# A gated recurrence on one core: both products of candidate and gate ahead of the high parts, two input terms ahead of the candidate product

## The chip, the cores and the metric

The kernel runs on one core of a Trainium2 chip. Such a core has engines with a queue each: TensorE (PE; its weight loads are shown apart as PEld), VectorE (DVE), ScalarE (ACT), GpSimd (POOL) and SyncE (SP), which issues the DMAs. Each engine works through its own instructions in order and waits on semaphores for the others. The metric is the device time of one execution in microseconds, the median over several runs.

## The reference

The layer has four parts. First a gated recurrence over 64 steps (64 sequences, width 256), then causal attention with one head of 64, a softmax weighting over the batch, and a mixture of eight experts of which two count per token. The change touches the recurrence alone:

```python
def step(h, xs):
    xzt, xrt, xht = xs                       # seq @ W_z, seq @ W_r, seq @ W
    z = sigmoid(xzt + h @ U_z + vz)          # v.: the condition's projection plus bias
    r = sigmoid(xrt + h @ U_r + vr)
    hh = tanh(xht + r * h @ U + vh)
    h_new = (1.0 - z) * h + z * hh
    return (h_new, h_new)
x = x + attention(scan(step, h0, xs))
x = x + experts(weighted(cond_1024, x))
```

## The kernel before

Everything of the recurrence lies transposed: features on 128 partitions, in two halves (`k` or `m` = 0, 1; `KC` is 2), and the 64 sequences along the free dimension. So each matrix of 256 x 256 is four products of 128 x 128 weights by 64 columns.

*The state* is kept as `h64` in float32 (scaled by 64) and, for the products with `U_r` and `U_z`, as a pair of half-precision parts: `h_high`, the rounded state, and `h_low`, the rest. The weights `u_rz` have two such parts as well. The candidate's product with `u_cand` is in float32.

*The input terms.* The products of the inputs with `W_r`, `W_z` and `W` are not made ahead of the scan. They are added into the same PSUM banks as the state's products, four steps of 64 sequences at a time (256 columns each). For four steps there are 36 such matmuls: six blocks of gate and half, two halves of the inner dimension, and three products of high and low parts. A step issues `FILL` = 9 of them, for the four steps to come, and the first three steps of the scan 12 each; the last four steps have none and issue four products of zeros instead. Of each step's terms, `FILL_FRONT` are issued ahead of the candidate product and the rest behind it (line 1235 and line 1244; the matmul itself is line 1163).

*One step on TensorE*, in this order: for each half of `h_high` eight products (line 1172; wait for `s_h_high`); for each half of `h_low` two products for the reset gate (wait for `s_h_low`; the first of the second half lets ScalarE start on `reset`), then four for the update gate; three products of the projections to query, value and key (line 1188) from step 4 on; the waits for the seeds of the PSUM banks and for the split inputs; the front input terms; for each half of `rh` two candidate products (line 1167; wait for `s_rh`); the remaining input terms.

*One step on ScalarE*: sigmoid to `reset` for each half (line 562), sigmoid to `update` (line 566), tanh to `cand` for each half (line 569). Between steps it seeds banks, rounds inputs to their high parts and copies results out.

*One step on VectorE*: `rh` for each half (line 845), `kept` = (update - 1) x h (line 849), and then the eight instructions that the change reorders. `weighed(k)` makes `zc` = 64 x cand x update (line 853) and waits for half k of `cand`; `high(k)` makes `h_high` = zc - kept, rounded (line 858), and waits for `zc` by a semaphore; `full(k)` makes `h` in float32 by the same subtraction (line 861); `state_low` makes `h_low` = h - h_high for each half (line 809). Between steps it seeds a bank, and makes the low parts of inputs and expert weights.

The order on each engine is written out by hand; there is no planner. The scan runs as one unrolled round of eight steps, a loop of six rounds, and a last one. Step 0 is set apart: its state is zero.

Of the kernel before, what the change touches and what calls it, by code (L numbers as in the profile page):

```python
# [46 lines left out]
STATE_BITS = 6  # L47
MASKED = -1.0e30
FILL = 9
FILL_FRONT = 1  # L50
BUSY_BEHIND = 4
QVK_FILL = 3

# [1 line left out]
def adaln_attn_ffn_kernel(nc, xT_in, x_in, condT_in, w_in, u_in, c_in, gate_bias_in, wqvk_in, wo_in,  # L55
                          weT_in, be_in, wrT_in, br_in, out):
    ctx = ExitStack()
    with ctx:
# [240 lines left out]
        def state(t):  # L299

            return h64[:, t % 2]
# [424 lines left out]
        def _(dve):  # L726
# [79 lines left out]
            def state_low(t, s, k):  # L806

                dve.wait_ge(s_h, t * KC + (k + 1))
                dve.tensor_tensor(h_low[:, k, s], state(s + 1)[:, k], h_high[:, k, s], ALU.subtract).then_inc(s_h_low, 1)
# [31 lines left out]
            def scan_step(i, s):  # L841
                t = i * (2 * GS) + s
                for k in range(KC):
                    dve.wait_ge(s_r, t * KC + (k + 1) - KC)
                    dve.scalar_tensor_tensor(rh[:, k, :], reset[:, k, :], 1.0 / STATE_SCALE, state(s)[:, k, :],  # L845
                                             ALU.mult, ALU.mult).then_inc(s_rh, 1)

                dve.wait_ge(s_z, t + 1)
                dve.scalar_tensor_tensor(kept[:], update[:], 1.0, state(s), ALU.subtract, ALU.mult)

                def weighed(k):
                    dve.wait_ge(s_cand, t * KC + (k + 1))
                    dve.scalar_tensor_tensor(zc[:, k, :], cand[:, k, :], STATE_SCALE, update[:, k, :], ALU.mult,  # L853
                                             ALU.mult).then_inc(s_zc, 1)

                def high(k):
                    dve.wait_ge(s_zc, t * KC + (k + 1) - KC)
                    dve.tensor_tensor(h_high[:, k, s], zc[:, k, :], kept[:, k, :], ALU.subtract).then_inc(s_h_high, 1)  # L858

                def full(k):  # L860
                    dve.tensor_tensor(state(s + 1)[:, k], zc[:, k, :], kept[:, k, :], ALU.subtract).then_inc(s_h, 1)

                weighed(0)
                high(0)
                weighed(1)
                full(0)
                high(1)
                full(1)
                for k in range(KC):
                    state_low(t, s, k)  # L870

            def scan_eight(i, last_round=False):
                first_round = isinstance(i, int) and i == 0
                for s in range(1 if first_round else 0, 2 * GS):
                    scan_step(i, s)
                    parity = s // GS
                    if s % GS == 0 and not (first_round and parity == 0) and not (last_round and parity == 1):
# [239 lines left out]
        def _(pe):  # L1117
# [40 lines left out]
            def issue(pieces, count):  # L1158
                for _ in range(count):
                    piece = next(pieces, None)  # L1160
                    if piece is not None:
                        dst, lhsT, rhs = piece
                        pe.matmul(dst, lhsT, rhs, start=False, stop=False, skip_group_check=True)  # L1163
# [27 lines left out]
            def scan_eight(i, last_round, first=0):  # L1191
                for s in range(first, 2 * GS):
# [40 lines left out]
                    if begun == 2 and more:  # L1233
                        pe.wait_ge(s_seed_z, i * 2 + (parity + 2))
                    issue(pieces, FILL_FRONT)
                    for k in range(KC):
                        pe.wait_ge(s_rh, t * KC + (k + 1) - KC)
                        for m in range(KC):
# [3 lines left out]
                            if k == KC - 1:  # L1242
                                last.then_inc(s_cgate, 1)
                    issue(pieces, FILL - FILL_FRONT + (SPLITS if first and parity == 0 else 0))
                    if not more:
# [288 lines left out]
```

## Time and profile before

| | |
|---|---|
| median of 3 runs | 492.65 us (492.46 to 493.56) |
| the profiled execution | 493.32 us, of which the span is 491.5 us |
| granted TensorE clock, mean | 0.993 |
| busy share of the span | PE 95%, PEld 82%, DVE 66%, ACT 38%, POOL 8% |
| chain that ended last, by engine | PE 81%, DVE 8%, ACT 5% |

The scan's steps with both gates lie between about 19 and 234 us of the span. A row of a timeline has the start, the time from the first start to the last end, the engine and line, the operation, what it writes and reads, its shape and how many instructions are merged; the bracket has the engine's idle time ahead and what ended it. Matmuls overlap and their ends are modelled, so their starts are read rather than their ends.

### The profile page before, as it was taken

To read this page: it belongs to the slowest core of one execution; us is meant where nothing else is said; L and a number is where in the kernel's file an instruction comes from. 1 tells how busy PE (TensorE), PEld (TensorE's weight loads), DVE (VectorE), ACT (ScalarE), POOL (GpSimd) and SP (SyncE) were. 2 spreads that over 40 slices of the span, in tenths; PEclk is the share of its full clock that TensorE was granted. 3 is DMA by queue.
4 is the path that set the end of the run, shared out by engine and by line. 5 is a ranking of instruction groups with operands and counts; after the bars stand their busy time and mean duration, and the time that the engine had idled before them with its cause. 6 is when DMAs were issued, how large, how long until landed. Compare 5 with 4: busy or idle time off the path is not lost.

```text
span 491.5 us, 12088 instructions
## 1 busy us (share of the span) xinstructions
PE 467.9 (95%) x4113; PEld 404.0 (82%) x4113; DVE 326.2 (66%) x1182; ACT 187.7 (38%) x604; POOL 39.2 (8%) x69
## 2 busy tenths in 40 slices
PE   8899999999999999999789999969999999999996
PEld 4788988988989889896589998658888888888884
DVE  3867667667767676765466633896666666666665
ACT  3555555555555554545666633311111111111110
POOL 3000000000000000000000010341111111111110
PEclk9999999999999999999899999998999999999999
DMA  7281010010101010010200000010000000000000
GB/s 265 74 279 47 23 40 25 21 43 21 43 0 43 21 43 0 2 33 4 84 0 1 2 2 0 1 43 22 23 21 23 31 23 21 21 21 21 23 31 22
DMA packets 18232, 17.98 MB, mean 37 GB/s; under 512 B 2328, under 2 KB 17440, under 8 KB 18208
## 3 DMA queue, kind: packets, MB, share of 16 engines
q1 hardware_dynamic: 18208, 17.66, 11.2%
q8 instruction: 15, 0.25, 0.2%
q14 instruction: 9, 0.07, 0.0%
HBM read 13.33 MB, written 4.19 MB: 36 GB/s over the span
## 4 chain that ended last, share of the span: by engine, by line
PE 81%; DVE 8%; ACT 5%; issue 2%; POOL 2%; DMA 1%; SPq 0%; DVEq 0%; POOLq 0%; ACTq 0%
PE bank L1407 34%; PE bank L1167 14%; PE bank L1163 12%; PE bank L1172 8%; ACT reset L562 4%; DVE rh L845 3%; PE bank L1357 3%; PE bank L1347 2%; POOL xl L455 1%; PE bank L1307 1%; PE bank L1327 1%; DMA rows<-in_u 1%; PE bank L1420 1%; PE bank L1319 1%; PE bank L1121 1%
## 5 line engine op out<-in xcount | busy, mean ns | idle before, releaser
L1407 PE MATMUL bank<-we_hi,xh 128*128 128x512 f32 x256 | 103.1, 403 | 4.3 <-POOL xl L455 4.0
L1407 PE MATMUL bank<-we_lo,xh 128*128 128x512 f32 x256 | 101.9, 398 | 0.0
L1407 PE MATMUL bank<-we_hi,xl 128*128 128x512 f32 x256 | 101.7, 397 | 0.0
L1068 DVE SCALAR_TENSOR_TENSOR acc_b<-bank,coef,acc_b 128x256 f32<-128x256 f32 x120 | 56.9, 478 | 35.0 <-ACT acc_b L646 35.0
L1167 PEld LDWEIGHTS bank<-rh,u_cand 128*128 128x128 f32 x504 | 61.0, 191 | 18.6 <-DVE rh L845 18.6
L1167 PE MATMUL bank<-rh,u_cand 128*128 128x64 f32 x504 | 69.6, 281 | 5.9 <-DVE rh L845 1.7
L455 POOL TENSOR_TENSOR xl<-x1T,xh 128x256 fp32r<-128x256 f32 x32 | 29.0, 907 | 416.3 <-ACT xh L630 416.3
L1407 PEld LDWEIGHTS bank<-we_hi,xh 128*128 128x128 f32 x256 | 48.4, 189 | 16.4 <-POOL xl L455 4.4
L646 ACT COPY acc_b<-bank 128x256 f32<-128x256 f32 x32 | 11.7, 373 | 124.2 <-PE bank L1420 124.2
L1407 PEld LDWEIGHTS bank<-we_hi,xl 128*128 128x128 f32 x256 | 48.5, 190 | 11.7
L853 DVE SCALAR_TENSOR_TENSOR zc<-cand,update 128x64 f32<-128x64 f32 x126 | 28.0, 222 | 44.1 <-ACT cand L569 44.1
L1407 PEld LDWEIGHTS bank<-we_lo,xh 128*128 128x128 f32 x256 | 48.5, 190 | 9.7
L1163 PE MATMUL bank<-seq_lo,w_hi 128*128 (+1 forms) x180 | 55.5, 309 | 0.0
L1163 PE MATMUL bank<-seq_hi,w_hi 128*128 (+1 forms) x180 | 55.3, 307 | 0.0
L562 ACT ACTIVATE reset<-bank,rz_scale 128x64 f32<-128x64 f32 x126 | 32.7, 311 | 54.9 <-PE bank L1172 54.9
L1163 PE MATMUL bank<-seq_hi,w_lo 128*128 (+1 forms) x180 | 50.5, 281 | 0.0
L1055 DVE SCALAR_TENSOR_TENSOR acc_a<-bank,coef,acc_a 128x256 f32<-128x256 f32 x90 | 42.9, 478 | 9.1 <-PE bank L1407 9.0
L569 ACT ACTIVATE cand<-bank 128x64 f32<-128x64 f32 x126 | 28.3, 225 | 48.4 <-PE bank L1167 48.4
L1172 PE MATMUL bank<-h_high,u_rz 128*128 128x64 f16 x1008 | 40.8, 194 | 0.0
L845 DVE SCALAR_TENSOR_TENSOR rh<-reset,h 128x64 f32<-128x64 f32 x126 | 27.2, 226 | 18.3 <-ACT reset L562 17.4
L1172 PEld LDWEIGHTS bank<-h_high,u_rz 128*128 128x128 f16 x1008 | 33.4, 98 | 3.5 <-DVE h_high L858 0.7
L1163 PEld LDWEIGHTS bank<-seq_hi,w_hi 128*128 128x128 f32 x180 | 34.0, 189 | 0.6
(175 smaller groups left out, 731.4 us busy)
## 6 DMA issues: line engine op xcount, KB each, us to landing
stage<-in_xT SPq DMA_DIRECT2D x16, 256.0 KB, 2.6
rows<-in_x SPq DMA_DIRECT2D x4, 1024.0 KB, 7.6
out<-acc_a SPq DMA_DIRECT2D x32, 128.0 KB, 1.7
we_stage<-in_weT SPq DMA_DIRECT2D x8, 256.0 KB, 2.9
rows<-in_c SPq DMA_DIRECT2D x1, 768.0 KB, 4.7
rows<-in_w SPq DMA_DIRECT2D x2, 384.0 KB, 6.6
rows<-in_u SPq DMA_DIRECT2D x1, 512.0 KB, 5.6
u_cand<-in_u SPq DMA_DIRECT2D x1, 256.0 KB, 7.1
```

What stands on the lines that cost most here:

```text
L455: pool.tensor_tensor(xl[:, p].rearrange("p k n -> p (k n)"), x1T[:, bass.ds((i * 2 + p) * D, D)], xh[:, p].rearrange("p k n -> p (k n)").b ...
L562: act.activation(reset[:, m, :], gate_steps(R_GATE, parity, m)[:, sl], ACT.Sigmoid, scale=rz_scale[:, 1:2]).then_inc(s_r, 1)
L569: act.activation(cand[:, m, :], gate_steps(H_GATE, parity, m)[:, sl], ACT.Tanh).then_inc(s_cand, 1)
L845: dve.scalar_tensor_tensor(rh[:, k, :], reset[:, k, :], 1.0 / STATE_SCALE, state(s)[:, k, :], ALU.mult, ALU.mult).then_inc(s_rh, 1)
L853: dve.scalar_tensor_tensor(zc[:, k, :], cand[:, k, :], STATE_SCALE, update[:, k, :], ALU.mult, ALU.mult).then_inc(s_zc, 1)
L1055: dve.scalar_tensor_tensor(even_sum, pair[:, 0:D], coef[:, bass.ds(j * E + 2 * q, 1)], rows[:, bass.ds(j * D, D)] if q == 0 else even_sum, ...
L1068: dve.scalar_tensor_tensor(odd_sum, pair[:, D:2 * D], coef[:, bass.ds(j * E + 2 * q + 1, 1)], odd_sum, ALU.mult, ALU.add).then_inc(s_pair_ ...
L1163: pe.matmul(dst, lhsT, rhs, start=False, stop=False, skip_group_check=True)
L1167: return pe.matmul(gate_steps(H_GATE, parity, m)[:, sl], u_cand[:, k, m * P:(m + 1) * P], rh[:, k, :], start=False, stop=(k == KC - 1), sk ...
L1172: return pe.matmul(gate_steps(gate, parity, m)[:, sl], u_rz[:, part, k, gate * D + m * P:gate * D + (m + 1) * P], state_part[:, k, sl_old] ...
L1357: last = pe.matmul(banks[2][:, j * RQW:(j + 1) * RQW], x1T[:, g * (TG * D) + j * D + k * P:g * (TG * D) + j * D + (k + 1) * P], rq[:, k, : ...
L1407: last = pe.matmul(banks[pair_banks[p][q]][:], x[:, p, k, :], w[:, k, cols], start=(n == 0), stop=(n == KC * SPLITS - 1))
```

## The change

Two edits. On VectorE, the second half's `weighed` moves ahead of the first half's `high`; all other instructions keep their order and their waits. On TensorE, `FILL_FRONT` goes from 1 to 2, so that a second input term of each step that has any is issued ahead of the candidate product, and one fewer behind it. The number of instructions stays.

```diff
-FILL_FRONT = 1
+FILL_FRONT = 2
...
                 weighed(0)
+                weighed(1)
                 high(0)
-                weighed(1)
                 full(0)
                 high(1)
                 full(1)
```

## Rows read from the trace of the kernel before

**Rows 1.** The page, part 1: busy time and share of the span by engine

```profile
PE 467.9 (95%) x4113; PEld 404.0 (82%) x4113; DVE 326.2 (66%) x1182; ACT 187.7 (38%) x604; POOL 39.2 (8%) x69
```

**Rows 2.** Chain of waits over one step: start us, us, what

```profile
158.10 1.00 PE bank L1163 x8
159.10 0.68 PE bank L1172 x20
```

**Rows 3.** Timeline of VectorE over one step and the start of the next

```profile
160.11 0.43 DVE L845 SCALAR_TENSOR_TENSOR rh<-reset,h 128x64 f32<-128x64 f32 x2
...
161.57 0.23 DVE L853 SCALAR_TENSOR_TENSOR zc<-cand,update 128x64 f32<-128x64 f32 x1 [0.70 <-ACT cand L569]
161.83 0.23 DVE L858 TENSOR_TENSOR h_high<-zc,kept 128x64 f16<-128x64 f32 x1
161.97 0.22 DVE L853 SCALAR_TENSOR_TENSOR zc<-cand,update 128x64 f32<-128x64 f32 x1
162.11 0.22 DVE L861 TENSOR_TENSOR h<-zc,kept 128x64 f32<-128x64 f32 x1
...
162.51 0.36 DVE L809 TENSOR_TENSOR h_low<-h,h_high 128x64 f16<-128x64 f32 x2
163.51 0.43 DVE L845 SCALAR_TENSOR_TENSOR rh<-reset,h 128x64 f32<-128x64 f32 x2 [0.64 <-ACT reset L562]
```

**Rows 4.** Timeline of VectorE, the last two steps

```profile
228.11 0.22 DVE L845 SCALAR_TENSOR_TENSOR rh<-reset,h 128x64 f32<-128x64 f32 x1 [0.65 <-ACT reset L562]
...
231.50 0.43 DVE L845 SCALAR_TENSOR_TENSOR rh<-reset,h 128x64 f32<-128x64 f32 x2 [0.64 <-ACT reset L562]
```

**Rows 5.** Timeline of TensorE's weight loads over the same step as rows 3

```profile
160.39 0.19 PEld L1167 LDWEIGHTS bank<-rh,u_cand 128*128 128x128 f32 x1 [0.27 <-DVE rh L845]
...
161.98 0.19 PEld L1163 LDWEIGHTS bank<-seq_lo,w_hi 128*128 128x128 f32 x1
162.10 0.19 PEld L1163 LDWEIGHTS bank<-seq_hi,w_lo 128*128 128x128 f32 x1
162.34 0.52 PEld L1172 LDWEIGHTS bank<-h_high,u_rz 128*128 128x128 f16 x16
162.79 0.13 PEld L1172 LDWEIGHTS bank<-h_low,u_rz 128*128 128x128 f16 x2
162.92 0.10 PEld L1172 LDWEIGHTS bank<-h_low,u_rz 128*128 128x128 f16 x1
```

**Rows 6.** Timeline of ScalarE: a step before, and the step of rows 3

```profile
156.36 0.52 ACT L562 ACTIVATE reset<-bank,rz_scale 128x64 f32<-128x64 f32 x2 [0.31 <-PE bank L1172]
...
161.31 0.23 ACT L569 ACTIVATE cand<-bank 128x64 f32<-128x64 f32 x1 [0.77 <-PE bank L1167]
161.53 0.23 ACT L569 ACTIVATE cand<-bank 128x64 f32<-128x64 f32 x1
```

**Rows 7.** Timeline of TensorE's weight loads, steps 1 and 2

```profile
19.99 0.97 PEld L1167 LDWEIGHTS bank<-rh,u_cand 128*128 128x128 f32 x8 [0.52 <-DVE rh L845]
...
22.74 0.30 PEld L1172 LDWEIGHTS bank<-h_low,u_rz 128*128 128x128 f16 x8
...
23.68 0.41 PEld L1167 LDWEIGHTS bank<-rh,u_cand 128*128 128x128 f32 x3 [0.52 <-DVE rh L845]
```

**Rows 8.** Timeline of VectorE, step 1

```profile
22.11 0.35 DVE L809 TENSOR_TENSOR h_low<-h,h_high 128x64 f16<-128x64 f32 x2
```

**Rows 9.** Groups by line, 32 to 219 us: busy us, mean ns, idle before

```profile
L858 DVE TENSOR_TENSOR h_high<-zc,kept 128x64 f16<-128x64 f32 x110 | 24.5, 222 | 1.9
```

**Rows 10.** Stretches: length, busy us by engine, granted TensorE clock, DMA share, GB/s

```profile
235.00:242.00 7.00, 4.82 (x36) 3.61 (x33) 2.87 (x6) 4.42 (x14) 0.00 (x0) 1.00 0.26 89
242.00:247.00 5.00, 4.43 (x25) 4.14 (x25) 1.41 (x3) 3.87 (x13) 0.00 (x0) 0.66 0.01 3
330.00:336.00 6.00, 5.49 (x17) 4.36 (x18) 4.11 (x11) 0.65 (x2) 0.46 (x1) 0.72 0.20 67
```

**Rows 11.** Timeline of TensorE's matmuls: the front input term

```profile
163.36 0.36 PE L1163 MATMUL bank<-seq_hi,w_hi 128*128 x1
```

## The prediction

> **What bounds the kernel now.** I read the page first: TensorE is busy for 95% of the span and VectorE for 66% [rows 1]. That looks like a kernel which ends when TensorE's work ends. The chain of waits says the same: one step of the scan has eight input terms for 1.00 us and twenty gate products for 0.68 on it, end to end and with no VectorE between them [rows 2]. Both views mislead here. The chain moves to another engine only where an engine sat idle, and TensorE's weight loads overlap, so a wait of less than one load leaves almost no idle time. So I read the timelines of one step, engine by engine.
>
> The step repeats every 3.40 us: `rh` starts at 160.11 and again at 163.51 [rows 3]. The spacing holds from there to 231.50 [rows 4], 21 steps at 3.40. I follow what each start waits for. From `rh` to the first weights of the candidate product (160.39, [rows 5]) are 0.28 us; to the first tanh (161.31, [rows 6]) 0.92; to the first `zc` (161.57, [rows 3]) 0.26; to the end of the second `h_low` (162.51 + 0.36 = 162.87) 1.30; to TensorE's third `h_low` weights (162.92, [rows 5]) 0.05; from there over ScalarE's `reset` to the next `rh` 0.59. The sum is 3.40, the whole period: a closed loop with no slack.
>
> The reader should look at the `h_low` weights. The two of k = 0 stand at 162.79, with 0.13 us for both [rows 5]; one load lasts 0.10, so they are 0.03 apart, and the third was due at 162.85. It starts at 162.92, which is 0.05 after the second `h_low` is done. So TensorE is 0.07 us early there and waits for VectorE; the input terms are not the bound of such a step. Ahead of the candidate product it waits too, 0.27 us for `rh` [rows 5]. And steps 60 to 63, which have no input terms left, are no shorter: `rh` at 228.11 and 231.50 [rows 4], 3.39 us.
>
> Steps 1 to 3 are different: twelve terms each and no q/k/v products. There all eight `h_low` weights run without a break (22.74, 0.30 us) [rows 7], the second `h_low` having ended at 22.11 + 0.35 = 22.46 [rows 8]. These steps last 23.68 - 19.99 = 3.69 us [rows 7], and TensorE bounds them.
>
> **The order on VectorE.** The chain of eight instructions from the first `zc` to the second `h_low` starts at 161.57, 161.83, 161.97 and 162.11, comes to the first `h_low` at 162.51 and, 0.36 - 0.22 = 0.14 later, to the second at 162.65 [rows 3]. Most starts are 0.135 apart (162.11 to 162.51 is three spacings), though an instruction lasts 0.22. Only the first pair is 0.26 apart, since `h_high` reads the `zc` just written and waits for it: 0.23 until it is done and 0.03 on top. In that hole the engine has nothing to do; the group of `h_high` shows it as 1.9 us of idle time in 55 steps, 0.034 each [rows 9].
>
> The change puts the second `zc` into the hole. It needs the second tanh, which ends at 161.53 + 0.23 = 161.76 [rows 6]; the hand-over from ScalarE takes 0.03 (161.31 + 0.23 to 161.57), so it starts at 161.79. Behind it the first `h_high` finds its `zc` done (161.80) and goes 0.135 to 0.14 later, at 161.93. The rest follow at 0.135: 162.07, 162.20, 162.335, 162.47 and 162.605. No further wait bites: the second `zc` is done at 162.02 and its `h_high` starts at 162.20; each `h` is done 0.22 after its start, and its `h_low` is due 0.27 after it or later. The end of the chain goes from 162.87 to 162.825. I take 0.04 us per step. The ends are 0.035 (each start behind a wait costs 0.14, as 161.83 to 161.97 did) and 0.045 (every spacing 0.135). Below nothing would need a spacing that no row of this engine shows between such small instructions.
>
> What waits longer: the first `h_high` ends 0.10 later (162.15 for 162.055), and behind it stand TensorE's gate products. Nothing else is queued behind the new wait for the tanh but the chain itself. ScalarE is not touched; where it is fullest it still idles 0.31 us ahead of `reset` [rows 6], and the loop shrinks by 0.04. SP's and POOL's queues pass nothing: no DMA moves.
>
> **The input term.** It costs 0.118 us behind the candidate product (weights at 161.98 and 162.10, [rows 5]). Moved ahead, it lies in the 0.27 us for which TensorE waits for `rh`, and leaves 0.15. The cover is the way over ScalarE and VectorE; if that were gone, the term would cost its 0.118 and be no worse than before. The waits for seeds and splits stand ahead of the first front term already and do not move.
>
> Behind the candidate product TensorE now reaches the first `h_high` at 162.34 - 0.12 = 162.22, and `h_high` is ready at 162.15 + 0.05 = 162.20: it just fits. The k = 1 products are due eight loads of 0.028 later (sixteen in 0.52 us, [rows 5]), at 162.44, and wait until 162.47; the first `h_low` makes it wait from 162.70 to 162.74; the second is there at 162.825 + 0.05 = 162.875, when TensorE has stood ready since 162.80. So in steps 4 to 59 the last hand-over still ends the wait, and the moved term by itself brings nothing there: its 0.118 us becomes a longer wait for `h_low`. In steps 1 to 3, which TensorE bounds, it brings the full 0.118, since 0.52 us stand idle ahead of the product [rows 7].
>
> **The sum.** Sixty steps (4 to 63, the last one in front of the closing q/k/v products) at 0.04 are 2.40 us; three at 0.118 are 0.35. Together 2.75 us, with ends at 60 x 0.035 + 0.35 = 2.45 and 60 x 0.045 + 0.35 = 3.05. What comes after the scan starts that much sooner and keeps its work. The profiled execution took 493.32 us, 491.5 of it the span; it would take 490.57. The median of the runs is 492.65, 0.67 less, so the forecast is 492.65 - 2.75 = 489.9.
>
> One thing may move around this. After the scan TensorE's granted clock falls to 1.2 GHz for a while twice: the mean is 0.66 over 242 to 247 us, after a stretch in which the engine was busy for 4.82 of 7.00 us, and 0.72 over 330 to 336 [rows 10]. The share lost is 0.34 x 5.00 = 1.7 us, and 0.28 x 6.00 = 1.7. Work that starts 2.75 us sooner may meet one such stretch less or one more: 1.7 us either way.
>
> **The rivals.** *TensorE bounds every step.* This is what the chain says [rows 2]. Then each of the 56 steps with nine terms gives 0.118, 6.6 us, and with the first three 0.35 the time is 485.7. Against it stands the third `h_low` load, 0.07 late [rows 5].
>
> *The order gives nothing.* If `h_high`, behind a `zc` that itself has just waited, starts 0.18 later instead of 0.14, the 0.04 is used up. Only the first three steps gain: 492.65 - 0.35 = 492.3. For it speaks that no row shows two instructions in this order behind a tanh; against it, that the `zc` at 161.97 and the instruction behind it are 0.14 apart [rows 3]. The Trainium skill, "VectorE: DVE Perf Modes", section "The DRAIN you can't avoid", bears on this: it says that the next operation starts only when the pipeline of the one before is empty, and that a semaphore behind each costs nothing on top, though it lets operations that are not held start earlier. By the strict reading filling the hole brings nothing and 492.3 would come out; the trace disagrees, with starts 0.135 apart for 0.22 long instructions and 0.26 where a wait stands between.
>
> *The front terms hold up the candidate product* (slower). The first input term behind half-precision products shows 163.36 to 163.72 [rows 11]; if the second can only stream behind that, it ends at 163.84, and `rh` is there at 163.75. Each of 56 steps then loses 0.09 and keeps its 0.04: 2.8 us lost, less 0.35 in the first steps and 4 x 0.04 in the last, gives 492.65 + 2.3 = 495.0. It decides from the point where a front term costs over 0.27 instead of 0.12, and gives a loss from 0.31. Against it: terms in a row start 0.12 apart.
>
> **How the numbers follow.** The forecast, with the clock's 1.7 us in it, 0.84; TensorE bounds every step 0.03; the order gives nothing 0.08; the front terms hold up the product 0.05. The range is 489.9 less and plus 1.7: 488.2 to 491.6, which takes in the ends of the sum (489.6 to 490.2) and leaves out the three rivals, 0.16. A measurement of this kernel tells about 0.2% from no change, 1.0 us. Faster by more: 0.84 + 0.03 = 0.87; within: 0.08; slower: 0.05.
>
> **What would show it.** After the change a step of the scan should last 3.36 us; the seven starts behind the first `zc` should be 0.22 and then 0.135 apart; the third `h_low` weights should still start 0.05 behind the second `h_low`; TensorE's wait ahead of the candidate product should be 0.15, and steps 1 to 3 should last 3.58. The forecast falls if the third `h_low` load comes later than 0.05 behind its data (TensorE bounds the step), if the wait ahead of the candidate product is gone, or if the second `zc` starts well after 0.22.

## The result and the profile after

| | kernel before | changed kernel |
|---|---|---|
| median of 15 runs | 493.48 us (491.84 to 495.54) | 491.15 us (489.28 to 493.04) |
| ratio | | 0.9955, 95% interval 0.9939 to 0.997 |
| the profiled execution | 493.32 us, span 491.5 | 491.92 us, span 490.1 |
| granted TensorE clock in it, mean | 0.993 | 0.986 |
| one step of the scan (median of steps 4 to 59) | 3.400 us | 3.362 us |
| first `rh` of step 1 to that of step 63 | 211.79 us | 209.17 us |

The changed kernel is 2.3 us faster; the forecast was 2.75 less, and 489.9 us with a range of 488.2 to 491.6. The median lies 1.25 us above that figure; 0.83 of this is the starting point, since the forecast set out from three runs of the kernel before (492.65) and fifteen have 493.48. The scan itself is 2.62 us shorter.

VectorE over one step, for [rows 3] (start, us to the last end, line, operation, how many):

```profile
154.39 0.23 DVE L845 SCALAR_TENSOR_TENSOR rh<-reset,h 128x64 f32<-128x64 f32 x1
...
155.85 0.45 DVE L853 SCALAR_TENSOR_TENSOR zc<-cand,update 128x64 f32<-128x64 f32 x2 [0.70 <-ACT cand L569]
156.21 0.22 DVE L858 TENSOR_TENSOR h_high<-zc,kept 128x64 f16<-128x64 f32 x1
156.35 0.22 DVE L861 TENSOR_TENSOR h<-zc,kept 128x64 f32<-128x64 f32 x1
156.49 0.22 DVE L858 TENSOR_TENSOR h_high<-zc,kept 128x64 f16<-128x64 f32 x1
156.62 0.22 DVE L861 TENSOR_TENSOR h<-zc,kept 128x64 f32<-128x64 f32 x1
156.76 0.35 DVE L809 TENSOR_TENSOR h_low<-h,h_high 128x64 f16<-128x64 f32 x2
...
157.75 0.23 DVE L845 SCALAR_TENSOR_TENSOR rh<-reset,h 128x64 f32<-128x64 f32 x1
```

The two `zc` are merged in one row of 0.45 us: the second starts 0.45 - 0.23 = 0.22 behind the first, as the second tanh allows. Behind it the starts are 0.14 and then 0.135 apart, without the hole of 0.26. The second `h_low` ends at 156.76 + 0.35 = 157.11, 1.26 us behind the first `zc`; before it was 1.30. The next `rh` comes 3.36 us after the last.

TensorE's weight loads in the same step, for [rows 5]:

```profile
156.50 0.54 PEld L1172 LDWEIGHTS bank<-h_high,u_rz 128*128 128x128 f16 x16
157.03 0.11 PEld L1172 LDWEIGHTS bank<-h_low,u_rz 128*128 128x128 f16 x2
157.16 0.10 PEld L1172 LDWEIGHTS bank<-h_low,u_rz 128*128 128x128 f16 x1
...
157.57 0.19 PEld L1163 LDWEIGHTS bank<-seq_hi,w_hi 128*128 128x128 f32 x1
157.68 0.19 PEld L1163 LDWEIGHTS bank<-seq_lo,w_hi 128*128 128x128 f32 x1
158.03 0.19 PEld L1167 LDWEIGHTS bank<-rh,u_cand 128*128 128x128 f32 x1 [0.16 <-DVE rh L845]
```

The sixteen `h_high` loads now take 0.54 instead of 0.52 us and the two pairs of `h_low` loads stand 0.13 apart: TensorE comes early to each and waits. The load at 157.16 is again 0.05 behind the end of the second `h_low`. Ahead of the candidate product two input terms stand at 157.57 and 157.68, and of the wait of 0.27 us 0.16 is left.

Steps 1 and 2, for [rows 7], and VectorE between them:

```profile
19.47 0.97 PEld L1167 LDWEIGHTS bank<-rh,u_cand 128*128 128x128 f32 x8 [0.41 <-DVE rh L845]
...
22.11 0.30 PEld L1172 LDWEIGHTS bank<-h_low,u_rz 128*128 128x128 f16 x8
...
23.09 0.41 PEld L1167 LDWEIGHTS bank<-rh,u_cand 128*128 128x128 f32 x3 [0.44 <-DVE rh L845]
```

```profile
22.43 0.29 DVE L883 TENSOR_REDUCE wq_range<-bank 128x1 f32<-128x128 f32 x1
22.75 0.15 DVE L885 TENSOR_SCALAR wq_range<-wq_range 128x1 int32<-128x1 int32 x1
22.82 0.38 DVE L845 SCALAR_TENSOR_TENSOR rh<-reset,h 128x64 f32<-128x64 f32 x2
```

The step lasts 23.09 - 19.47 = 3.62 us instead of 3.69, not the 3.58 that a whole input term would give. `rh` follows directly on two small instructions that find the range of the attention weights (lines 883 and 885): they had been hidden behind TensorE and now hold `rh` up, which starts 0.395 us behind the start of `reset` instead of 0.347.

The span of this execution is only 1.4 us shorter, though the scan is 2.62. The scan began 0.52 sooner (first `rh` at 19.19 instead of 19.71), and what follows it took 1.7 longer, 261.7 for 260.0 us. There the granted clock differs, for [rows 10] (length, busy us by engine, granted clock):

```profile
228.40:237.90 9.50, 6.85 (x48) 5.05 (x48) 4.59 (x16) 5.69 (x18) 0.00 (x0) 1.00 0.37 112
237.90:244.80 6.90, 6.12 (x28) 5.75 (x29) 2.24 (x4) 3.96 (x13) 0.00 (x0) 0.51 0.00 0
...
326.60:333.50 6.90, 5.19 (x12) 4.14 (x13) 5.19 (x14) 0.00 (x0) 1.66 (x1) 0.51 0.17 58
```

TensorE worked at 1.2 GHz over two stretches of 6.9 us, the first behind 9.5 us in which it was busy for 6.85. The share of the clock lost there is 0.49 x 6.90 = 3.4 us in each, where the execution before lost 1.7 in each [rows 10]. Together that is 3.4 us more of lost share, and the time behind the scan grew by half of it, 1.7. Whether the change does this is for the experiments.

### The profile page after: what moved, and what is told of

Read it like the earlier page. It is cut to its first block, busy times and chain, and to the rows that moved or that the text cites. A ratio compares the mean times of both kernels' runs of the same rounds, so it can differ in the third digit from the quotient of the medians.

```text
span 490.1 us, 12085 instructions
## 1 busy us (share of the span) xinstructions
PE 470.8 (96%) x4110; PEld 408.2 (83%) x4113; DVE 326.2 (67%) x1182; ACT 187.8 (38%) x604; POOL 39.2 (8%) x69
## 4 chain that ended last, share of the span: by engine, by line
PE 89%; DVE 5%; POOL 2%; ACT 2%; DMA 1%; issue 1%; SPq 0%; DVEq 0%; POOLq 0%; ACTq 0%
PE bank L1407 35%; PE bank L1167 14%; PE bank L1163 13%; PE bank L1172 11%; PE bank L1188 4%; PE bank L1357 3%; PE bank L1347 2%; PE bank L1327 2%; PE bank L1307 1%; POOL xl L455 1%; DMA rows<-in_u 1%; PE bank L1319 1%; PE bank L1420 1%; PE bank L1313 1%; PE bank L1338 1%
## 5 line engine op out<-in xcount | busy, mean ns | idle before, releaser
L1163 PE MATMUL bank<-seq_hi,w_lo 128*128 (+1 forms) x180 | 55.4, 308 | 0.0
L1163 PE MATMUL bank<-seq_lo,w_hi 128*128 (+1 forms) x180 | 50.5, 281 | 0.0
L1172 PE MATMUL bank<-h_high,u_rz 128*128 128x64 f16 x1008 | 41.8, 194 | 0.0
```

Source lines behind the costliest of these rows:

```text
L1172: return pe.matmul(gate_steps(gate, parity, m)[:, sl], u_rz[:, part, k, gate * D + m * P:gate * D + (m + 1) * P], state_part[:, k, sl_old] ...
```

## The experiments

**The order alone.** VectorE's new order, one input term ahead as before:

```diff
-FILL_FRONT = 2
+FILL_FRONT = 1
```

> The new order on VectorE alone; one input term ahead of the candidate product as before. Theory (VectorE's chain closes the loop of a step): steps 4 to 59 last 3.36 us as with both edits, since TensorE, 0.07 us early before, still has 0.03 left; steps 1 to 3 keep their 3.69. Time 2.3 us below the kernel before. Rival (TensorE's work behind the candidate product bounds the step, the moved input term brings the gain): a step stays at 3.40 and the time within 0.5 us of before.

Measured: 491.25 us, ratio 0.9955 (0.9935 to 0.9975); 3.361 us a step. The end of VectorE's chain and the loads of `h_low`:

```profile
158.09 0.36 DVE L809 TENSOR_TENSOR h_low<-h,h_high 128x64 f16<-128x64 f32 x2
```

```profile
157.95 0.52 PEld L1172 LDWEIGHTS bank<-h_high,u_rz 128*128 128x128 f16 x16
158.40 0.13 PEld L1172 LDWEIGHTS bank<-h_low,u_rz 128*128 128x128 f16 x2
158.40 0.19 PEld L1172 LDWEIGHTS bank<-h_low,u_rz 128*128 128x128 f16 x3
```

The first two loads are 0.03 apart; three together last 0.19 us, so the third starts at 158.40 + 0.19 - 0.10 = 158.49, where 158.46 was its turn. It is bound by the `h_low` that ends at 158.45, and TensorE had the 0.03 us in hand that the theory left it. The order alone gives the gain of a step. The rival, that the moved term brings it, falls. Steps 1 and 3 keep their 3.69 and 3.70 us.

In this execution step 2 lasted 4.10 us. GpSimd and VectorE in it:

```profile
26.21 0.73 POOL L448 TENSOR_TENSOR be<-be,be_hi 8x256 fp32r<-8x256 f32 x1
26.27 0.75 DVE L809 TENSOR_TENSOR h_low<-h,h_high 128x64 f16<-128x64 f32 x1
```

The second `h_low` starts while GpSimd subtracts (line 448) and lasts 0.75 us instead of 0.22, until 0.08 us after GpSimd has ended. The same is there in eight of the fourteen profiles, with either order on VectorE, and in each of them that step lasts 4.0 to 4.3 us. In the other six at most an `rh` is lengthened by it, by 0.25 us or less, and no step is longer than 3.71. GpSimd starts when its operand has landed, so which instruction it meets differs from execution to execution. No experiment moved it; that one holds up the other is read from the traces alone.

**The input term alone.** The kernel before with `FILL_FRONT = 2`:

```diff
-FILL_FRONT = 1
+FILL_FRONT = 2
```

> Two input terms ahead of the candidate product alone; VectorE's order as before. Theory: steps 4 to 59 stay at 3.40 us, and TensorE's weights for the second half of h_low still start 0.05 us behind their data; only steps 1 to 3 fall, to about 3.58. Time 0.3 us below before, not to be told from no change. Rival (TensorE bounds): a step falls to 3.28 and the time by 6 to 7 us.

Measured: 493.73 us, ratio 1.0001 (0.9983 to 1.0018); 3.400 us a step.

```profile
159.76 0.35 DVE L809 TENSOR_TENSOR h_low<-h,h_high 128x64 f16<-128x64 f32 x2
```

```profile
159.47 0.58 PEld L1172 LDWEIGHTS bank<-h_high,u_rz 128*128 128x128 f16 x16
160.04 0.11 PEld L1172 LDWEIGHTS bank<-h_low,u_rz 128*128 128x128 f16 x2
160.17 0.11 PEld L1172 LDWEIGHTS bank<-h_low,u_rz 128*128 128x128 f16 x2
...
161.04 0.74 PEld L1167 LDWEIGHTS bank<-rh,u_cand 128*128 128x128 f32 x6 [0.16 <-DVE rh L845]
```

The time that the term takes out of the wait ahead of the product (0.16 us idle instead of 0.27) comes back as waits behind it: the sixteen `h_high` loads last 0.58 us instead of 0.52, as the second half of them waits for its data, and the first `h_low` load comes 0.08 behind the last of them instead of 0.03. The second pair of `h_low` loads stands as before, at 160.17, 0.13 after the first pair and 0.06 behind 159.76 + 0.35. So TensorE waits as long as before in another place, and does not bound the step. Of the first three steps, which were to fall to 3.58, the third lasts 3.58, the first 3.66, with `rh` held up by line 885 again, and the second 4.13, beside GpSimd's line 448 as above. The expected 0.3 us is too little to show in the time.

**The clock.** Both kernels once more, to see the clock beside each time; no edit.

> The kernel before, once more, to have the granted clock beside each time. Theory (what the time spreads by is TensorE's granted clock behind the scan): runs with the higher mean clock are the shorter ones, about 1 us for each 0.0035 of clock, and the scan itself lasts the same in every run. Rival (the changed kernel loses clock that the kernel before keeps): at the kernel before all runs stand at 0.993 or above, while the changed one had 0.986 to 0.997.

> The changed kernel, once more, on the same chip as the others. Theory: 2.6 us below before in the scan's length, and at equal granted clock the same in the whole time; median 2 to 3 us below. Rival (part of the gain is given back behind the scan for good): at equal clock only 1 to 1.5 us below.

Measured: the kernel before 493.79 us, ratio 0.9998 (0.9979 to 1.0017); the changed one 490.5 us, ratio 0.9938 (0.9916 to 0.996). The kernel before in this profile:

```profile
231.20:492.90 261.70, 246.72 (x1288) 206.50 (x1288) 169.03 (x421) 67.46 (x204) 33.72 (x52) 0.97 0.06 21
...
240.80:247.60 6.80, 6.10 (x27) 5.72 (x28) 2.23 (x4) 3.96 (x13) 0.00 (x0) 0.50 0.01 2
329.50:336.40 6.90, 5.21 (x12) 4.12 (x13) 5.17 (x13) 0.00 (x0) 1.64 (x1) 0.51 0.17 58
```

Here the kernel before has the two long stretches itself, and 261.7 us behind the scan like the changed one. Over all runs whose mean clock is known (in brackets how many):

| mean granted clock | 0.986 | 0.990 | 0.993 | 0.996 | 0.997 |
|---|---|---|---|---|---|
| kernel before, mean us | 495.1 (20) | 494.2 (13) | 493.4 (38) | 492.4 (14) | 492.4 (7) |
| changed kernel, mean us | 492.4 (6) | 491.6 (2) | 490.7 (6) | 489.75 (5) | 490.0 (2) |
| difference | 2.7 | 2.6 | 2.7 | 2.7 | 2.4 |

At an equal clock the change is worth 2.65 us, weighted by the number of runs (0.2 either way), which agrees with the scan's 2.62 and 0.04 for the hand-over behind step 63. The rival, that part of it is given back behind the scan, falls: both kernels meet long and short stretches, the lowest clock in 20 of 92 and 6 of 21 runs, and most of the spread of some 3 us between runs goes with the clock.

**How far the cover reaches.** The changed kernel with no, three and four terms ahead of the candidate product:

```diff
-FILL_FRONT = 2
+FILL_FRONT = 0
...
+FILL_FRONT = 3
...
+FILL_FRONT = 4
```

> VectorE's new order with no input term ahead of the candidate product, all nine behind it. Theory (VectorE's chain closes the loop only while TensorE reaches h_low in time; with one term ahead it was 0.03 us early): TensorE now comes 0.08 us too late, the load for the second half of h_low starts 0.14 instead of 0.05 us behind its data, and steps 4 to 59 last 3.45 us. Time 2.8 us above the kernel before. Rival (the terms behind the product are hidden whatever their number): 3.36 us a step and 2 us below before.

> VectorE's new order with three input terms ahead. Theory: of the 0.16 us for which TensorE still waits ahead of the candidate product 0.04 is left; steps 4 to 59 stay at 3.36 us and only steps 1 to 3 lose another 0.12 each, to 3.46. Time 0.35 us below the changed kernel, 3 us below before. Rival (the front terms hold up the product): steps above 3.36 and no gain over the changed kernel.

> VectorE's new order with four input terms ahead. Theory: two terms more than the changed kernel are 0.24 us, 0.08 more than TensorE's wait of 0.16; the candidate product starts 0.08 late, steps 4 to 59 last 3.44 us, steps 1 to 3 fall to about 3.40. Time 0.9 us above the kernel before, 3.5 above the changed one. Rival (TensorE takes terms ahead in time that does not show in its records): still 3.36 a step.

Measured with none ahead: 500.51 us, ratio 1.014 (1.0105 to 1.0175), 7 us above the kernel before where 2.8 was expected. A step lasts 3.53 us instead of 3.45, and every fourth one 3.46. VectorE's `rh` and the loads:

```profile
163.77 0.35 DVE L809 TENSOR_TENSOR h_low<-h,h_high 128x64 f16<-128x64 f32 x2
...
164.87 0.43 DVE L845 SCALAR_TENSOR_TENSOR rh<-reset,h 128x64 f32<-128x64 f32 x2
168.40 0.43 DVE L845 SCALAR_TENSOR_TENSOR rh<-reset,h 128x64 f32<-128x64 f32 x2 [0.75 <-ACT reset L562]
171.86 0.43 DVE L845 SCALAR_TENSOR_TENSOR rh<-reset,h 128x64 f32<-128x64 f32 x2 [0.75 <-ACT reset L562]
175.39 0.43 DVE L845 SCALAR_TENSOR_TENSOR rh<-reset,h 128x64 f32<-128x64 f32 x2
```

```profile
161.68 0.41 PEld L1167 LDWEIGHTS bank<-rh,u_cand 128*128 128x128 f32 x3 [0.53 <-issue]
...
164.20 0.30 PEld L1172 LDWEIGHTS bank<-h_low,u_rz 128*128 128x128 f16 x8
```

The part that was forecast is there. The `h_low` loads run unbroken from 164.20, the third 0.06 later at 164.26, 0.14 behind the end of the second `h_low` (164.12): TensorE bounds the step. The rest is a second effect. The candidate product's first load starts at 161.68, 0.11 behind the end of the first `rh` (161.34 + 0.23) instead of 0.05. In three steps of four the wait for a bank's seed stands right ahead of the wait for `rh`; with no term between them the load has two waits, and in the trace the one for `rh` runs as an instruction of the sequencer of its own in these steps alone. In the fourth step there is no seed to wait for, and that step is 0.07 us shorter (168.40 to 171.86).

With three ahead: 490.62 us, ratio 0.9938 (0.9916 to 0.9961); 3.361 us a step, as expected. Of the gain in the first three steps, only step 2 shows it (3.45 us, expected 3.46). Step 1 stays at 3.63, and step 3 lasts 3.71, with an `rh` of 0.47 us beside GpSimd's line 448. So the scan lasts 209.08 us against 209.17 and 209.15 of the two profiles of the changed kernel.

With four ahead: 491.54 us, ratio 0.9961 (0.9942 to 0.998), where 494 was expected; 3.377 us a step instead of 3.44. TensorE's idle time ahead of the candidate's loads, 32 to 219 us (the last figures: busy us, mean ns, idle us before), in the changed kernel, with three and with four:

```profile
L1167 PEld LDWEIGHTS bank<-rh,u_cand 128*128 128x128 f32 x444 | 53.8, 191 | 9.2 <-DVE rh L845 9.2
```

```profile
L1167 PEld LDWEIGHTS bank<-rh,u_cand 128*128 128x128 f32 x445 | 53.9, 191 | 2.8 <-DVE rh L845 0.5
```

```profile
L1167 PEld LDWEIGHTS bank<-rh,u_cand 128*128 128x128 f32 x440 | 53.8, 191 | 0.0
```

9.2, 2.8 and 0.0 us in 55 steps are 0.17, 0.05 and nothing. The fourth term should have come 0.08 late and came 0.015 late. Idle time is counted from the end of a load of 0.19 us, but loads of input terms start 0.12 apart, so there was 0.07 more room than the idle time shows: two terms of 0.12 meet 0.16 + 0.07 = 0.23, which leaves 0.01.

**One instruction fewer on VectorE.** If VectorE's chain sets the step, then so does its number of instructions. The two `h` become one of 128 columns:

```diff
-                def full(k):
-                    dve.tensor_tensor(state(s + 1)[:, k], zc[:, k, :], kept[:, k, :], ALU.subtract).then_inc(s_h, 1)
+                def full():
+                    dve.wait_ge(s_zc, (t + 1) * KC - KC)
+                    dve.tensor_tensor(state(s + 1), zc[:], kept[:], ALU.subtract).then_inc(s_h, KC)
...
                 high(0)
-                full(0)
+                full()
                 high(1)
-                full(1)
```

> The changed kernel, but the two halves of h in float32 by one instruction of 128 columns, between the two h_high; the second h_low waits for the second h_high. Theory (what sets the step is the number of instructions in VectorE's chain): seven instructions instead of eight; the second h_low ends about 0.07 us sooner, but the second h_high 0.07 later, so that TensorE's products on it become the bound and 0.04 to 0.05 of it remains: a step of 3.31 to 3.325 us, 2.3 to 3 us below the changed kernel, some 5 below before. Rival (the longer instruction costs what two cost, or holds up the gate products): 3.36 or more, no gain over the changed kernel.

Measured: 491.46 us, ratio 0.9965 (0.9946 to 0.9985); 3.373 us a step, no gain over the changed kernel. VectorE's first `h_high` and the merged instruction stand 0.19 us apart, where other neighbours are 0.135 apart. I took that for a wait written with an expression of its own, and wrote it as `h_high` writes its:

> As merged_full, but the wait of the merged instruction is written with the same expression as that of h_high. Theory (in merged_full that wait ran as a sequencer instruction of its own, 0.19 us between the first h_high and the merged instruction instead of 0.135): the wait rides on the instruction again, VectorE's chain ends 0.05 us sooner, and so do TensorE's products on the second h_high; a step lasts 3.31 us, the time is 3 us below the changed kernel at an equal clock. Rival (the merged instruction itself is what costs): 3.36 again.

Measured: 491.77 us, ratio 0.9972 (0.9956 to 0.9987); 3.372 us a step. The theory of that run falls; the wait still runs by itself, once in each of the 63 steps (how many, ns, first and last start):

```profile
L862 DVEq EVENT_SEMAPHORE  x63: 21/21/21, 21.2 to 231.7; - x63
```

```profile
160.76 0.22 DVE L859 TENSOR_TENSOR h_high<-zc,kept 128x64 f16<-128x64 f32 x1
160.95 0.29 DVE L863 TENSOR_TENSOR h<-zc,kept 128x128 f32<-128x128 f32 x1
161.16 0.22 DVE L859 TENSOR_TENSOR h_high<-zc,kept 128x64 f16<-128x64 f32 x1
161.29 0.35 DVE L809 TENSOR_TENSOR h_low<-h,h_high 128x64 f16<-128x64 f32 x2
```

Still 0.19 from `h_high` to the merged `h`. With it, TensorE's order was changed in a run of its own: in the second half the reset gate's products on `h_high` and `h_low` come first and the update gate's on `h_high` behind them.

```diff
                         for gate, m in ((R_GATE, 0), (Z_GATE, 0), (Z_GATE, 1), (R_GATE, 1)):
+                            if k == KC - 1 and gate == Z_GATE:
+                                continue
...
+                    for m in range(KC):
+                        for part in range(2):
+                            gate_product(Z_GATE, parity, sl, m, KC - 1, part, h_high, (s - 1) % (2 * GS))
```

> As merged_folded, and on TensorE the products of the update gate with the second h_high come behind the reset gate's. Theory (in merged_full TensorE's eight products on the second h_high stand between its arrival and the reset gate): the load for the second h_low starts 0.05 us behind its data again, and a step lasts 3.30 to 3.31 us, equal to merged_folded or 0.01 below it. Rival (TensorE's products on the second h_high are the whole bound): 0.1 us less in each step, 3.21.

Measured: 490.56 us, ratio 0.9945 (0.9928 to 0.9961); 3.353 us a step, 0.02 less than with the old order on TensorE, but not the 3.30 that was built on the wait riding along. TensorE's products on the second `h_high` were a bound, but the rival's 3.21 is not there: VectorE follows at once.

What was left to explain the lone wait is that the merged instruction adds two to its semaphore. With one, and the counts behind it changed accordingly:

```diff
-                    dve.tensor_tensor(state(s + 1), zc[:], kept[:], ALU.subtract).then_inc(s_h, KC)
+                    dve.tensor_tensor(state(s + 1), zc[:], kept[:], ALU.subtract).then_inc(s_h, 1)
```

> As merged_folded, but the merged instruction raises its semaphore by one instead of two. Theory (in merged_folded the instruction could not carry its wait because it adds two to its semaphore, and the wait ran by itself, 0.19 us between the first h_high and it): the spacing falls to 0.135 to 0.14, the chain on VectorE ends 0.05 us sooner than in merged_folded, and TensorE, bound by its products on the second h_high, follows: 3.32 us a step, 2.5 us below the changed kernel. Rival (the wait stands alone for another reason): 3.37 again.

> As merged_single, with TensorE's order of merged_reset_first (the update gate's products on the second h_high behind the reset gate's). Theory: 0.05 us below merged_reset_first's 3.353 as VectorE's chain ends sooner, so 3.30 us a step, with the load for the second h_low 0.05 us behind its data; 3.5 to 4 us below the changed kernel at an equal clock. Rival (the wait stands alone for another reason): 3.35 again.

Measured: 488.52 us, ratio 0.9892 (0.9866 to 0.9919), 3.313 us a step; and with the reset gate first 486.71 us, ratio 0.985 (0.9821 to 0.9879), 3.294 us a step. The last one's VectorE and weight loads:

```profile
156.69 0.22 DVE L862 TENSOR_TENSOR h_high<-zc,kept 128x64 f16<-128x64 f32 x1
156.82 0.28 DVE L866 TENSOR_TENSOR h<-zc,kept 128x128 f32<-128x128 f32 x1
157.03 0.22 DVE L862 TENSOR_TENSOR h_high<-zc,kept 128x64 f16<-128x64 f32 x1
157.16 0.35 DVE L812 TENSOR_TENSOR h_low<-h,h_high 128x64 f16<-128x64 f32 x2
```

```profile
157.43 0.11 PEld L1176 LDWEIGHTS bank<-h_low,u_rz 128*128 128x128 f16 x2
157.57 0.10 PEld L1176 LDWEIGHTS bank<-h_low,u_rz 128*128 128x128 f16 x1
```

The merged instruction follows `h_high` by 0.13 to 0.14, no wait stands between them, and a step is 0.06 shorter than with the increment by two, with either order on TensorE. The third `h_low` load still starts 0.05 behind its data (157.16 + 0.35), so VectorE's chain closes this loop too. This version is faster than both kernels, by 1.5% against the one before and by 4.3 us in the scan against the changed one (204.89 for 209.17).

## Why the prediction was right, and where it was off

*The loop.* That a step of 3.40 us is a closed loop over VectorE, with TensorE 0.07 us early, is shown from both sides: the moved term alone changes no step from 4 on (3.400 us in both), the order alone changes each by 0.039, and with no term ahead, when TensorE comes late, the third load falls 0.14 behind its data. The reading of the page and of the chain of waits as a bound of TensorE would have forecast 485.7; neither view changed its verdict with the change (TensorE's share of the chain is 89% after).

*The order on VectorE.* Forecast 0.04 us a step, with ends of 0.035 and 0.045; measured 0.038. The second `zc` starts 0.22 behind the first, and the instruction behind a waiting one 0.14 later, as forecast. For sixty steps that is 2.28 us instead of 2.40. The rival with 492.3 falls, since the `h_high` behind the waiting `zc` starts 0.14 later and not 0.18. The strict reading of the Trainium skill, "VectorE: DVE Perf Modes", section "The DRAIN you can't avoid", stood beside that rival: the next operation starts only when the pipeline of the one before is empty. The trace disagrees with that reading, with starts 0.135 apart for 0.22 long instructions; the same section lets an operation that is not held start earlier.

*The input term.* Forecast 0.118 in each of the first three steps, 0.35; measured 3.694, 3.706 and 3.694 against 3.627, 3.574 and 3.585, together 0.31. This is the term that was mis-sized: "TensorE bounds them" held in step 1 only until VectorE's instructions of lines 883 and 885 came up, 0.05 us short of the whole term (3.627 for 3.576). The prediction has no term for what VectorE does besides the chain in these steps.

*The sum.* 2.75 was forecast; 2.62 were measured from the first `rh` to the last, and 0.04 come behind it. Of these 0.12 lie in one step of 3.52 us, step 11, which no term of the sum had. The kernel before in it:

```profile
56.45 0.22 DVE L853 SCALAR_TENSOR_TENSOR zc<-cand,update 128x64 f32<-128x64 f32 x1
...
56.84 0.22 DVE L858 TENSOR_TENSOR h_high<-zc,kept 128x64 f16<-128x64 f32 x1
```

The second `h_high` starts 0.39 us behind the second `zc`, where 0.27 is usual. All three profiles with the old order on VectorE have this step; of the eleven with the new one nine have not, and two with the merged instruction have 0.055 us of it. Why was not tried. Without it the change would be worth 2.54 us, as both terms came out smaller than forecast; that 2.65 at an equal clock stands so near 2.75 is in part luck.

*The clock.* The medians of the first comparison differ by 2.3 us, those of the second by 3.0, and by 2.65 at an equal clock; the range of 1.7 either way had allowed for that. Its reason was mis-sized: it took the whole lost share of a stretch, 1.7 us, as lost time. In the result both stretches grew by that much, and the time behind the scan by 1.7 for the two together, half of it.

*The rivals.* "The front terms hold up the candidate product" is refuted at two and three terms. Its price was too high as well: even four terms cost 0.015 us a step, where it had put 0.09 at two. The idle time of 0.27 us, from which its limit was taken, understates the room ahead of the product by the 0.07 us in which loads overlap.

## What to carry to other kernels

A chain of waits names the engine that was never idle, not the one that is waited for; where loads overlap, look for the one load whose spacing is not the others', and compare its start with the end of what it reads. In a chain of small dependent instructions put an independent one into each hand-over, then cut the number of instructions, and see that each still carries its wait: the merged instruction gained nothing until it did. Where a time spreads with the granted clock, compare runs at the same clock before a loss of some tenths of a per cent is explained.

## What was not expected of the hardware

An instruction of VectorE that raises its semaphore by two did not carry its wait: the wait ran by itself, 0.19 us from the neighbour to the instruction instead of 0.135, and a step was 0.06 us longer; by one, it was carried. On TensorE two waits ahead of one load cost 0.06 to 0.07 us in the same way, which an input term between them had hidden. Whether the chip demands a wait of its own there, or the building of the program makes one, these runs do not show.

A small instruction of VectorE's chain that started while GpSimd subtracted lasted 0.69 to 0.75 us in eight profiles, until just behind GpSimd's end, while instructions on a single column, beside the same subtraction, kept their 0.14 to 0.16.
